# Head attention: query and value in one PSUM bank, both keys in another, biases as matmul rows, scores after the first half of the projections

**Profiler page.** One profiled execution on the slowest core, in us unless ns is written; L12 is line 12 of the kernel. 1 busy time (PEld: TensorE's weight loads), 2 busy tenths in 40 slices (PEclk: granted clock), 3 DMA queues, 4 the chain that ended last, 5 costly groups with the idle time before them and its releaser, 6 DMA issues. The chain is left out here.

```text
span 3953.8 us, 65847 instructions; the slowest of 8 cores (3932.0 to 3953.8 us)
## 1 busy us (share of the span) xinstructions
PE 3380.1 (85%) x24577; PEld 1766.4 (45%) x24832; DVE 1806.5 (46%) x2622; ACT 1293.1 (33%) x2633; POOL 254.8 (6%) x134
## 2 busy tenths in 40 slices
PE   5578888888868999999998488788757999999998
PEld 2255555555534444444443244444433444444443
DVE  1145665666553333333332566666543444444443
ACT  0046555655632111221110566556522110111100
POOL 0000000000000000000000101111000111011111
PEclk8778999989988999999999576666768999999999
DMA  9700111011077333122325211221019110111110
GB/s 225 185 28 33 38 38 38 34 38 38 24 130 130 86 86 86 47 55 70 86 64 99 68 44 53 68 66 55 28 41 179 64 64 27 38 64 64 64 43 33
DMA packets 113698, 269.23 MB, mean 68 GB/s; under 512 B 12710, under 2 KB 23974, under 8 KB 113388
## 3 DMA queue, kind: packets, MB, share of 16 engines
q1 hardware_dynamic: 74444, 202.03, 16.6%
q0 software_dynamic: 32608, 50.38, 8.5%
q10 hardware_dynamic: 6336, 12.58, 1.0%
HBM read 246.14 MB, written 69.21 MB: 80 GB/s over the span
## 5 line engine op out<-in xcount | busy, mean ns | idle before, releaser
L1486 DVE SCALAR_TENSOR_TENSOR acc<-pb,gate,acc 128x512 f32<-128x512 f32 x512 | 384.2, 750 | 509.6 <-PE pb L1421 509.6
L417 PE MATMUL pb<-r_xnT,wbig 128*128 128x256 bf16 x3072 | 420.8, 302 | 125.1 <-ACT r_gf L522 57.5
L1421 PE MATMUL pb<-we_sb,h2T 128*128 128x512 bf16 x1995 | 457.7, 389 | 3.9 <-issue 1.4
L860 PE MATMUL pb<-xt,wbig 128*128 128x512 bf16 x2007 | 442.5, 380 | 4.3 <-ACT xt L890 2.2
L1421 PE MATMUL pb<-wbig,h2T 128*128 128x512 bf16 x2014 | 443.9, 380 | 2.0 <-issue 0.2
L417 PEld LDWEIGHTS pb<-r_xnT,wbig 128*128 128x128 bf16 x3072 | 316.3, 108 | 221.9 <-issue 144.5
L903 ACT ACTIVATE su<-pb,v_cuv 128x512 bf16<-128x512 f32 x176 | 121.0, 687 | 648.9 <-PE pb L860 648.8
L844 PE MATMUL pb<-wout_sb,s_bf 128*128 128x512 bf16 x1376 | 312.9, 381 | 16.0 <-DVE xo L955 10.3
L942 DVE SCALAR_TENSOR_TENSOR s_bf<-pb,v_cuv,su 128x512 bf16<-128x512 f32 x176 | 132.1, 750 | 405.6 <-PE pb L860 371.6
L1421 PEld LDWEIGHTS pb<-we_sb,h2T 128*128 128x128 bf16 x2048 | 204.0, 100 | 252.6 <-issue 22.1
L860 PEld LDWEIGHTS pb<-xt,wbig 128*128 128x128 bf16 x2048 | 200.1, 98 | 244.5 <-issue 5.7
(11 more groups left out here) (192 smaller groups left out, 3988.2 us busy)
## 6 DMA issues: line engine op xcount, KB each, us to landing
r_xs<-x SPq DMA_DIRECT2D x32, 512.0 KB, 3.7
xb_s<-r_hs SPq DMA_DIRECT2D x32, 512.0 KB, 2.8
xb<-xb_s SPq DMA_DIRECT2D x32, 512.0 KB, 9.5
xr<-x SPq DMA_DIRECT2D x64, 256.0 KB, 3.9
xo<-xb_s SPq DMA_DIRECT2D x64, 256.0 KB, 4.8
x_s<-xo SPq DMA_DIRECT2D x64, 256.0 KB, 3.5
x1b<-x_s SPq DMA_DIRECT2D x32, 512.0 KB, 4.2
xf_s<-hb SPq DMA_DIRECT2D x32, 512.0 KB, 5.0
```

Source lines behind the costliest of these rows:

```text
L417: mm = e.matmul(bank[:, 0:TT], wv_[key][:, kc, 128 * j:128 * (j + 1)], xv[:, kc, :], start=(kc == 0), stop=(kc == NCH - 1))
L860: mm = e.matmul(pb[2 * (j % 2) + ug][:, 0:TT2], strips[j // 2][:, kc, 256 * (j % 2) + 128 * ug:256 * (j % 2) + 128 * (ug + 1)], xt2v[:, kc ...
L1421: mm = e.matmul(pb[n % 6][:, 0:512], hv[:, kc, 128 * i:128 * (i + 1)], wev[x][:, kc, 512 * hf:512 * (hf + 1)], start=(kc == 0), stop=(kc = ...
L1486: do.go(e.scalar_tensor_tensor(out=a, in0=pb[n % 6][:, 0:512], scalar=gates[m % 2][:, 8 * i + x:8 * i + x + 1], in1=a, op0=ALU.mult, op1=A ...
```

**Starting point.**

| what | us |
|---|---|
| median of 3 runs (range) | 3956.62 (3949.07 to 3964.53) |
| the profiled execution, its own time | 3955.44 |
| its span on the slowest core | 3953.8 |
| its PE busy | 3380.1 (85%) |
| its DVE busy | 1806.5 (46%) |
| its ACT busy | 1293.1 (33%) |

**Computes.**

```python
h = _rmsnorm(x, gamma1)
q = (h @ Wq + bq).reshape(b, t, H, HD)
kv = ((h @ Wdown + bdown) @ Wup + bup).reshape(b, t, H, 2 * HD)
k, v = jnp.split(kv, 2, axis=-1)
att = jnp.einsum('bthd,btgd->bthg', q, k) / np.sqrt(HD).astype(np.float32)
att = jax.nn.softmax(att, axis=-1)
out = jnp.einsum('bthg,btgd->bthd', att, v).reshape(b, t, D)
x = x + (out @ Wo + bo)
```

**Patch.** A chunk's query and value now share one bank (two halves of 256 columns), its two keys the other, and ACT evicts each bank with one 128x512 copy: 17 evictions per tile instead of 33. The biases of the up projection and of the query become rows 64 and 96 of a 128-row up weight (a high and a low bf16 part), against rows of ones in z; this adds one matmul per chunk, that of the query bias. These rows are made at the start of the part, from DMA loads and DVE operations. The scale 0.125 of the query moves into the exponential. The scores run after the first half of the slot's projections instead of before it. On DVE the normalisation of a later subtile moves ahead of the softmax and its statistics between subtraction and sum; on ACT half of the head's evictions move behind the exponential; the normalised rows have two buffers instead of four.

```diff
@@ -114,8 +114,9 @@
     FMV = {"w1": NCH, "b1": NCH, "w2": NCH, "b2": NCH, "bq": NCH, "bk": NCH, "bg": NCH, "gnw": NCH,
-           "gnb": NCH, "gamma1": NCH, "gamma2": NCH, "cuv": 2 * NPC, "f_bq": NCH, "f_bup": 3 * NCH}
+           "gnb": NCH, "gamma1": NCH, "gamma2": NCH, "cuv": 2 * NPC}
+    fbias_h = din("f_bias_rows", [1, 4 * D])
...
@@ -742,8 +742,8 @@
-    fWu_sb = wbig[0:HD, 2 * NCH * D:2 * NCH * D + 3 * D]
-    fWd_sb = wbig[:, 2 * NCH * D + 3 * D:2 * NCH * D + 3 * D + NCH * HD]
+    fWu_sb = region[2][:, 0:4 * D]
+    fWd_sb = region[2][:, 4 * D:4 * D + NCH * HD]
...
-    hrs = [sb("hr%d" % i, [128, D], BF16, p3s) for i in range(4)]
+    hrs = [sb("hr%d" % i, [128, D], BF16, p3s) for i in range(2)]
     hnT = [sb("hnT%d" % i, [128, NCH * TT], BF16, p3s) for i in range(2)]
-    Qs = [sb("Qs%d" % i, [128, NCH * TT], BF16, p3s) for i in range(2)]
+
+    QV = [sb("QV%d" % i, [128, 2 * NCH * TT], BF16, p3s) for i in range(2)]
     Kc = [sb("Kc%d" % i, [128, 2 * NCH * TT], BF16, p3s) for i in range(2)]
-    Vf = [sb("Vf%d" % i, [128, NCH * TT], BF16, p3s) for i in range(2)]
     VT = [sb("VT%d" % i, [128, NCH * TT], BF16, p3s) for i in range(2)]
-    z_bf = sb("z_bf", [HD, TT], BF16, p3s)
+    z_bf = sb("z_bf", [128, TT], BF16, p3s)
     Sm = sb("Sm", [128, D], F32, p3s)
     Pm = sb("Pm", [128, D], BF16, p3s)
-    spare = [wbig[:, 19968 + D * i:19968 + D * (i + 1)] for i in range(4)]
-    PT, Of = spare[0:2], spare[2:4]
+    spare = [region[2][:, 4608 + D * i:4608 + D * (i + 1)] for i in range(3)]
+    PT, Of = spare[0:2], [spare[2], sb("Of1", [128, D], BF16, p3s)[:]]
     sq_junk = sb("sq_junk", [128, D], BF16, p3s)
     bst = sb("bst", [128, 12], F32, p3s)
     mv = sb("mv", [128, 4 * 2], F32, p3s)
@@ -1006,6 +1006,11 @@
     tiled = lambda s: (s // 2 + 1, s % 2)
 
     def p3_sync(e):
+
+        for i in range(4):
+            for p in (64, 96):
+                e.dma_start(out=hbs[4 + i][p:p + 1, :], in_=fbias_h[:, D * i:D * (i + 1)],
...
@@ -1056,36 +1061,41 @@
                     mm = e.matmul(pb[2 + n % 2][0:HD, 0:TT], wdv[:, kc, :], hv[:, kc, :],
                                   start=(kc == 0), stop=(kc == NCH - 1))
                 mm.then_inc(S["pj3"], 1)
-            n += 1 - k + 8 * part
+
+            def up(bank, half, kind, j, start=True):
+                return e.matmul(bank[:, TT * half:TT * (half + 1)],
+                                fWu_sb[:, D * kind + 128 * j:D * kind + 128 * (j + 1)], z_bf[:],
+                                start=start, stop=True)
+
             for j in range(4 * k + 2 * part, 4 * k + 2 * part + 2):
-                if n >= 2:
-                    e.wait_ge(S["pE3"], n - 1)
+                n = 17 * tau + 1 + 2 * j
+                bank = pb[2 + n % 2]
+                e.wait_ge(S["pE3"], n - 1)
                 for kc in range(NCH):
-                    mm = e.matmul(pb[2 + n % 2][:, 0:TT], wqv[:, kc, 128 * j:128 * (j + 1)],
-                                  hv[:, kc, :], start=(kc == 0), stop=(kc == NCH - 1))
-                mm.then_inc(S["pj3"], 1)
-                n += 1
-                for kind in range(3):
-                    e.wait_ge(S["pE3"], max(n - 1, 33 * tau + 1))
-                    e.matmul(pb[2 + n % 2][:, 0:TT],
-                             fWu_sb[:, D * kind + 128 * j:D * kind + 128 * (j + 1)], z_bf[:],
-                             start=True, stop=True).then_inc(S["pj3"], 1)
-                    n += 1
+                    e.matmul(bank[:, 0:TT], wqv[:, kc, 128 * j:128 * (j + 1)], hv[:, kc, :],
+                             start=(kc == 0), stop=False)
+                e.wait_ge(S["pE3"], 17 * tau + 1)
+                up(bank, 0, 3, j, start=False)
+                up(bank, 1, 2, j).then_inc(S["pj3"], 1)
+                bank = pb[2 + (n + 1) % 2]
+                e.wait_ge(S["pE3"], n)
+                up(bank, 0, 0, j)
+                up(bank, 1, 1, j).then_inc(S["pj3"], 1)
 
         def value_transposes(tau):
-            e.wait_ge(S["pE3"], 33 * (tau + 1))
+            e.wait_ge(S["pE3"], 17 * (tau + 1))
             e.wait_ge(S["hTE3"], 8 * (tau + 1))
             if tau:
                 e.wait_ge(S["OE3"], 4 * 2 * tau)
             for b in range(2):
                 for g in range(8):
                     tr = e.transpose(pb[4 + 3 * b][:].bitcast(BF16)[:, 128 * g:128 * (g + 1)],
-                                     Vf[tau % 2][:, 128 * (8 * b + g):128 * (8 * b + g + 1)], identb[:])
+                                     QV[tau % 2][:, 2048 + 128 * (8 * b + g):2048 + 128 * (8 * b + g + 1)], identb[:])
                 tr.then_inc(S["vT3"], 1)
...
         def scores(s):
-            q, kk = Qs[s // 2 % 2], Kc[s // 2 % 2]
-            e.wait_ge(S["pE3"], 33 * (s // 2 + 1))
+            q, kk = QV[s // 2 % 2], Kc[s // 2 % 2]
+            e.wait_ge(S["pE3"], 17 * (s // 2 + 1))
...
@@ -1131,14 +1141,15 @@
                 mm.then_inc(S["wo3"], 1)
 
         e.wait_ge(ahead["w3"], 16 * 4)
+        e.wait_ge(S["bup"], 4)
         for s in SLOTS:
             tau, k = tiled(s)
             if s >= 1:
                 values(s - 1)
+            if 0 <= tau < NT:
+                project(tau, k, 0)
             if 0 <= s < NSUB:
                 scores(s)
-            if 0 <= tau < NT:
-                project(tau, k, 0)
             if 0 <= s < NSUB and k == 0:
                 value_transposes(s // 2)
             if k == 1 and 0 <= tau + 1 < NT:
...
-        def head_out(tau):
+        def head_out(tau, b):
             hv = hnT[tau % 2][:].rearrange("p (c t) -> p c t", t=TT)
             if tau >= 2:
-                e.wait_ge(S["pj3"], 33 * (tau - 1))
-            for b in range(2):
-                e.wait_ge(S["hT3"], 2 * tau + b + 1)
-                for c in range(4):
-                    do.go(e.activation(out=hv[:, 4 * b + c, :],
-                                       in_=pb[4 + 3 * b][:].bitcast(BF16)[:, 256 * c:256 * (c + 1)],
-                                       func=AF.Copy, scale=fm("gamma1")[:, 4 * b + c:4 * b + c + 1]),
-                          "hTE3")
+                e.wait_ge(S["pj3"], 17 * (tau - 1))
+            e.wait_ge(S["hT3"], 2 * tau + b + 1)
+            for c in range(4):
+                do.go(e.activation(out=hv[:, 4 * b + c, :],
+                                   in_=pb[4 + 3 * b][:].bitcast(BF16)[:, 256 * c:256 * (c + 1)],
+                                   func=AF.Copy, scale=fm("gamma1")[:, 4 * b + c:4 * b + c + 1]),
+                      "hTE3")
 
         def project_out(tau, k, part):
-            qv3 = Qs[tau % 2][:].rearrange("p (q j t) -> p q j t", t=4, j=NCH)
-            kv3 = Kc[tau % 2][:].rearrange("p (q s j t) -> p q s j t", s=2, t=4, j=NCH)
-            vv3 = Vf[tau % 2][:].rearrange("p (q j t) -> p q j t", t=4, j=NCH)
-            n = 33 * tau + 17 * k
+            qv4 = QV[tau % 2][:].rearrange("p (x q j t) -> p x q j t", x=2, t=4, j=NCH)
+            kv4 = Kc[tau % 2][:].rearrange("p (q s j t) -> p s q j t", s=2, t=4, j=NCH)
+            halves = lambda bank: bank[:].rearrange("p (x q t) -> p x q t", x=2, t=4)
             if k == 0 and part == 0:
+                n = 17 * tau
                 e.wait_ge(S["pj3"], n + 1)
-                do.go(e.activation(out=z_bf[:], in_=pb[2 + n % 2][0:HD, 0:TT], func=AF.Identity,
+                e.wait_ge(S["bup"], 4)
+                do.go(e.activation(out=z_bf[0:HD, :], in_=pb[2 + n % 2][0:HD, 0:TT], func=AF.Identity,
                                    bias=fbdown[:]), "pE3")
                 if tau >= 2:
                     e.wait_ge(S["S3"], 4 * (tau - 1))
                     e.wait_ge(S["vT3"], 2 * (tau - 1))
-            n += 1 - k + 8 * part
             for j in range(4 * k + 2 * part, 4 * k + 2 * part + 2):
+                n = 17 * tau + 1 + 2 * j
                 e.wait_ge(S["pj3"], n + 1)
-                quads = lambda bank: bank[:, 0:TT].rearrange("p (q t) -> p q t", t=4)
-                do.go(e.activation(out=qv3[:, :, j], in_=quads(pb[2 + n % 2]), func=AF.Identity,
-                                   scale=np.float32(0.125), bias=fm("f_bq")[:, j:j + 1]), "pE3")
-                n += 1
-                for kind in range(3):
-                    e.wait_ge(S["pj3"], n + 1)
-                    dst = vv3[:, :, j] if kind == 2 else kv3[:, :, kind, j]
-                    do.go(e.activation(out=dst, in_=quads(pb[2 + n % 2]), func=AF.Identity,
-                                       bias=fm("f_bup")[:, 8 * kind + j:8 * kind + j + 1]), "pE3")
-                    n += 1
+                do.go(e.activation(out=qv4[:, :, :, j], in_=halves(pb[2 + n % 2]), func=AF.Copy), "pE3")
+                e.wait_ge(S["pj3"], n + 2)
+                do.go(e.activation(out=kv4[:, :, :, j], in_=halves(pb[2 + (n + 1) % 2]), func=AF.Copy),
+                      "pE3")
 
         def values_out(tau):
             if tau >= 2:
...
             if k == 1 and 0 <= tau + 1 < NT:
-                head_out(tau + 1)
+                head_out(tau + 1, 0)
```

(81 more changed lines are left out.)

**Forecast.** No engine was taken as full in the head attention; PE does most, with small waits. Slots save 22 to 32 us, the start costs about 8: -14 to -24 us, taken as -20, so 3937 us, range 3895 to 3968.

**Outcome.** The edit saved 1.1% of the run time.

The median of the changed kernel is 3912.66 us. Set against the kernel before on the same chip the ratio is 0.9886, with a 95% interval of 0.9854 to 0.9918: 1.1% faster, about 45 us. In some executions the cores of one die run at a lower clock, whatever the kernel; no comparison here uses them.

The account below looks back on a forecast made before the run.

Parts of the forecast that it names:

- A chunk falls from 3.05 to 2.3 us at full clock: Head attention projections on PE: 3.05 to 2.3 us per chunk at full clock, 3.70 to 3.3 at half, extra bias matmul included.
- PE alone would save 95 us: Head attention: shorter chunks and smaller score gaps save PE some 3 us per slot, near 95 us, mostly off the path.
- PE waits about 2 us a slot for that chain: Head attention: values start 12.4 us after scores end, PE has about 10 us of work between, so waits about 2 us.
- So a slot gets 0.7 to 1 us shorter: Head attention, about 32 slots of 22.4 us: net saving 0.7 to 1 us per slot, 22 to 32 us in all.
- Some weight on a clock that stays high longer: PE's clock staying high longer was given some weight in taking -20 us from a sum of -14 to -24 us.
- The bias rows cost 8 us once: Start of the head attention: memsets and four rounds of three DVE operations, partly behind loads, delay it about 8 us once.
- The strongest way to the other side: Head attention: softmax chain grows to 13.5 us, issue gaps only move; slots 0.4 us longer, 3978 us; chance of slower 0.15.

**Why the prediction had the direction and half the size.**

The main cause of the gain is the merging of the banks. Put into the kernel before with its wide evictions, with 64-row matmuls, the old orders and no bias rows, it takes the kernel to 0.9812 of its time (interval 0.9793 to 0.9831), 74 us less. That kernel leaves the biases of query, keys and value out, so it prices the banks and could not be used as it is: the wide copies add no bias, and the bias rows are what replaces it.

The whole change gives 45 us, because its other parts cost more than they bring. Two more measured steps lead from the merged banks alone to the changed kernel. With all the new orders and the making of the bias rows added, still over 64 rows, the ratio is 0.9957: 57 us are lost. With 128 rows instead of 64 in the up projection it is 0.9886: 28 us come back (26 us when 64 rows of zeros are added to the kernel before). Of the 57 us, 17 to 18 are a later start: from the last DVE operation of the feed-forward part to the first projection the five kernels that make the bias rows take 53.2 to 54.4 us, the four others 34.6 to 36.2. About 35 are the orders, as a slot takes 21.15 us instead of 20.03. The late scores on PE are about 22 us of this (3871 and 3884 us with the scores first again, beside about 3900 us), priced beside 128 rows and by two executions only. The other 13 or so belong to the orders on DVE and ACT, or to 64 rows making the late scores dearer; no run prices them apart.

The prediction was 3937 us, 20 us less than before; 3912.66 us lies inside its range. Step by step:

- *A chunk falls from 3.05 to 2.3 us at full clock, with two banks freed by one wide eviction each.* Right, a little better: from the start of one chunk's query to the next it measured 2.30 us in the changed kernel just after the clock had risen (2626.86 to 2629.16 us), 2.09 us at full clock (2635.69 to 2637.78 us), and 2.20 with the banks alone. PE stops once for ACT, for 0.62 us, instead of twice, for 0.50 and 0.64 us.
- *PE alone would save 95 us, but the late scores put the softmax chain on the path, 12.4 us from the end of the scores to the next values.* Right: 2631.23 to 2643.77 us is 12.5 us. That this bounds the slot is shown by leaving out the maximum: one operation of 1.2 us less on DVE made a slot 1.22 us shorter and the kernel 41 us faster.
- *PE waits about 2 us a slot for that chain.* Too small: 3.65 us (58.4 us in 16 waits). The wait is what the chain leaves over behind PE's work, and this work took 8 to 9 us of the 12.5 and not 10.
- *So a slot gets 0.7 to 1 us shorter.* This is the step that failed in size: it got 1.78 us shorter (21.95 to 20.17), about 55 us over 31 slots instead of 22 to 32. (The 22.4 us that the forecast gave a slot was a count of 15 slots in 336 us, where 15.3 fit.) A slot of 21.4 to 21.7 us with a chain of 12.4 leaves some 9 us for values, first projections and scores, the part of the slot ahead of the chain. That is what they cost at half clock: 1.3 and 0.7 us for values and scores before, and two chunks of 3.3 by the estimate. In the changed kernel it takes 6.5 and 7.5 us in two successive slots, because it runs mostly at full clock.
- *Some weight on a clock that stays high longer.* The direction was right and the price, about 1 us of the 20, far too low. From 2460 to 2796 us the granted clock, as a fraction of 2.4 GHz, was 0.69 before and 0.85 after. I had looked for the cause in the length of PE's stops. A good part is the width instead: with 64-row matmuls the changed kernel has 0.76, and with 64 rows of zeros added the kernel before has 0.77, at the same order and count of matmuls. The rest comes with the merged banks: alone, over 64 rows, they have 0.78.
- *The bias rows cost 8 us once, partly hidden behind loads.* Twice as much: 17.1 us. I had assumed that DVE does this work while it waits for the loads. It does not, since its program waits for the constants first:

```profile
2191.84 3.47 DVE L1247 MEMSET wbig<- 64x4096 bf16 x1 [15.83 <-DMA sbrep<-mod_s]
...
2199.69 1.22 DVE L1300 TENSOR_TENSOR wbig<-hb,Pm 1x1024 bf16<-1x1024 f32 x1
2201.08 1.49 DVE L1291 BATCH_NORM_STATS2 bst<-x1b 128x6 f32<-128x512 f32 x2 [0.17 <-DVE wbig L1300]
```

  These lines are from the changed kernel. DVE idles 15.83 us, then sets and converts for 9 us, and only then takes the first statistics, at 2201.08 us; in the kernel before they began at 2190.89 us. The rest of the 17 us comes from the same conversions in the next slots, which lie between the first subtiles' steps, and from PE's start: it waits for the last conversion and begins its transposes at 2225.62 us, though the two normalised rows that they need were ready at 2221.53 us.
- *The strongest way to the other side: issue gaps only move, and the chain grows.* The gaps before the scores did go; some stood up elsewhere (8.7 us before the down projection in 336 us). The chain did not grow: 12.5 us, where 12.4 had been expected and 13.5 feared. But the part of this rival that says that the order is a cost was right: put alone into the kernel before, the new orders made a slot 0.42 us longer and the kernel 14 us slower (1.0037, interval 1.0022 to 1.0051).

The Trainium skill, "TensorE: Matmul & The Clock Gate", section "What's actually happening", says that the throttled clock is the default and that recent activity of PE releases it. The traces agree as far as that goes: in the changed kernel PE works densely at 0.53 for 3.2 us after its wait, and has 0.95 in the next 3.6 us. Why 64 more rows of zeros raise the clock is not shown by these runs; that they do is.

How much of the merged banks' gain is the wider copy on ACT, and how much the smaller number of handovers, stays open: with two narrow copies per bank, neither with a bias, two executions took 3926 and 3943 us, where the changed kernel would take about 3910.

**What to carry to other kernels.**

Where two engines hand small banks back and forth, put two results into a bank and hand over once: here PE's stops per chunk counted for more than the matmuls, and the kernel gained 74 us with one more matmul per chunk. Before an operation is moved later in a software pipeline, add up the chain that hangs on it up to the next use; here PE had 20 us of other work between the scores and the next values (2600.35 to 2621.00 us in the kernel before), which hid the softmax; with half of the projections moved ahead, its chain of 12.5 us bound the slot, so the order was a cost while the banks were the gain. Price a stretch that stops less or works on more rows also at the higher clock, and put one-off preparations ahead of the first wait for data, not behind it: in the kernel before with rows of zeros added, whose memsets stand ahead of that wait, the first projection came no later (35.1 us after the last feed-forward operation on DVE, 36.2 without them).

**What the runs showed of the hardware.**

- Zeros in 64 more rows of a matmul raised the granted clock: the kernel before went from 0.69 to 0.77 in the same stretch and became 26 us faster, with nothing else in its loop changed. Over the whole program each of the 8 cores shows it, in the executions compared: 0.893 to 0.907 with the zeros, 0.880 to 0.890 without.
- In the changed kernel the records still have 1.00 for PE's idle stretch of 4.5 us (2639.20 to 2643.70 us, 0.05 us busy); lower values stand with the next work, 0.60 from 2643.70 to 2647.00 us and, after the idle stretch before, 0.53 from 2623.70 to 2626.90 us.
- A DVE operation with two inputs in SBUF was held up by a POOL operation that was under way. In the changed kernel:

```profile
2606.32 2.34 POOL L1326 TENSOR_TENSOR hb<-hb,borep 128x1024 f32<-128x1024 f32 x1 [21.69 <-ACT hr L1233]
...
2607.49 2.25 DVE L1269 SCALAR_TENSOR_TENSOR hb<-x1b,mv,Brep 128x1024 f32<-128x1024 f32 x1
```

  POOL ends at 2608.66 us; the DVE operation ends at 2609.74, 1.1 us later, and takes 2.25 us, while in the next slot, where POOL ends 0.13 us after it starts, it takes 1.27. The Trainium skill, "SBUF — State Buffer", section "SBUF: two separate sides", says that a DVE operation with two SBUF inputs and a GpSimd operation that reads SBUF, as this one does, share ports under an exclusive lock, held for a whole instruction; this row agrees.
